# Fewer unread products in steps 11 to 16, and a last expert result that is split over two engines and two queues

### Which function is being tuned?

```python
h = tok(x, conv_w, conv_b, gamma, beta, dense_w, dense_b)     # 16x16 patches, layer norm, dense
n = layernorm(h)
q, k, v = (heads(n @ w.T + b) for ...)                        # 8 heads of 16
out = ((q @ k.T) / sqrt(16) * decay) @ v
h = h + silu(n @ wg.T + bg) * out
n = layernorm(h)
top_scores, top_idx = top_k(sigmoid(n @ gate_w.T), 2)
y = (silu(buf @ w1) * (buf @ w3)) @ w2                        # 64 experts, up to 256 rows each
h = h + silu(n @ sw1) * (n @ sw3) @ sw2 + sum(y[chosen] * weight)
```

### Which lines change?

In steps 11 to 16 the first of the two unread products of a step is no longer issued, and in step 16 the extra one (the third) isn't either; steps 17 to 20 keep all three, and the twelve products after the loop stay. The last group's result is copied out of PSUM in two halves, one (experts 0 and 2 of the four) by VectorE and stored by SyncE's queue, the other (experts 1 and 3) by ScalarE and stored by ScalarE's queue. GpSimd waits for the last stores last, behind the waits for earlier ones.

```diff
+        LATE = NB - OVER
 ...
-            for q in range(OVER + 1, NB):
+            for q in range(OVER + 1, NB - 1):
                 sp.wait_ge(ys_ready, q + 1)
                 sp.dma_start(first_blocks(group(q)), ys[:, q % NY]).then_inc(put_late, 16)
+            sp.wait_ge(ys_ready, NB)
+            sp.dma_start(first_blocks(NEG - 1)[:, 0::PE_EX], ys[:, (NB - 1) % NY, 0::PE_EX]).then_inc(put_late, 16)
 ...
             def idle_product(i, n):
-                if i == NT - TG - 1 and n == 0:
+                if i == NT - TG - 1:
                     pe.wait_ge(yT_ready, NG)
                 nc.tensor.matmul(CONV[:, 0:2 * P], W[:, 0], W[:, 1:3], start=True, stop=True)
 ...
                 if g >= NG:
-                    return idle_product(i, n)
+                    if n == 1 or i > NT:
+                        idle_product(i, n)
+                    return
 ...
-                if i >= NT:
+                if i > NT:
                     idle_product(i, 2)
 ...
                 with pe.If(more > n):
+                    pe.wait_ge(odd_ready, 1)
 ...
+            z = (NB - 1) % NY
+            act.wait_ge(ey_ps, NB)
+            act.wait_ge(put[z], 16 * stores(NB - 1))
+            act.wait_ge(put_over, 16 * EG)
+            nc.scalar.activation(ys[:, z, 1::PE_EX], Y[(NB - 1) % 2][:, 1, 0:EG // PE_EX * P].rearrange(
+                "p (q n) -> p q n", n=P), ACT.Copy).then_inc(odd_ready, 1)
+            act.wait_ge(odd_ready, 1)
+            act.dma_start(first_blocks(NEG - 1)[:, 1::PE_EX], ys[:, z, 1::PE_EX]).then_inc(put_late, 16)
             for p in range(NS):
                 shared_gate(p)
 ...
                 half = EG // PE_EX * P
+                if q == NB - 1:
+                    nc.vector.tensor_copy(ys[:, z, 0::PE_EX], Y[u][:, 0, 0:half].rearrange("p (q n) -> p q n", n=P)
+                                          ).then_inc(ys_ready, 1)
+                    return
 ...
-            pool.wait_ge(put_over, 16 * EG)
-            pool.wait_ge(put_late, 16 * (NB - 1 - OVER))
+            pool.wait_ge(conv_ps, NG)
             for z in range(NY):
                 pool.wait_ge(put[z], 16 * stores(NY * NB + z))
-            pool.wait_ge(conv_ps, NG)
+            pool.wait_ge(put_over, 16 * EG)
+            pool.wait_ge(put_late, 16 * LATE)
             for t in range(NT):
                 for k in range(TOPK):
                     pool.indirect_dma_start(
```

More of the change, by code:

```diff
@@ L254, in tower @@
         pr_in = [sem(f"pr_in{n}") for n in range(NT)]
+        odd_ready = sem("odd_ready")
         fin_ready, stored = sem("fin_ready"), sem("stored")
@@ L1004, in evac_out @@
                 if q >= NB:
-                    dve.wait_ge(put_late, 16 * (NB - 1 - OVER))
+                    dve.wait_ge(put_late, 16 * LATE)
                 if q >= NB or q == OVER + NY:
```

### What does the profiler show before the change?

How to read it: one execution, slowest core, us unless ns; L and a number is a source line. 1 busy time by engine, 2 the same in 40 slices (tenths; PEclk the granted TensorE clock), 3 DMA queues, 4 the chain that set the end, 5 groups by cost and what they waited for, 6 DMA issues and landing times.

```text
span 220.7 us, 4621 instructions
## 1 busy us (share of the span) xinstructions
PE 167.7 (76%) x1492; PEld 117.6 (53%) x1492; DVE 126.4 (57%) x459; ACT 88.8 (40%) x261; POOL 96.8 (44%) x129
## 2 busy tenths in 40 slices
PE   0878999999999999999995969999996555510000
PEld 0324556666666667776653858888884333300000
DVE  2334534577777788877787805776766232239321
ACT  2002386667666777777621025655551101000000
POOL 4002411145455556566666401233310377777760
PEclk9999999999999999999999979999999999995555
DMA  6999999999999974401010195989436111124330
GB/s 232 398 305 357 279 330 421 420 415 359 391 333 311 293 216 121 120 28 36 27 34 25 52 282 154 268 267 298 121 94 195 39 54 56 48 64 135 103 83 24
DMA packets 29358, 42.96 MB, mean 195 GB/s; under 512 B 2897, under 2 KB 21521, under 8 KB 28049
## 3 DMA queue, kind: packets, MB, share of 16 engines
q1 hardware_dynamic: 26320, 35.27, 48.2%
q0 software_dynamic: 3008, 7.34, 11.2%
HBM read 24.45 MB, written 18.15 MB: 193 GB/s over the span
## 4 chain that ended last, share of the span: by engine, by line
PE 55%; POOL 17%; DMA 10%; issue 8%; DVE 3%; ACT 2%; SPq 2%; POOLq 1%; DVEq 0%
POOL X L1114 13%; PE conv_counts L426 8%; PE bank L601 7%; PE scores L491 7%; DMA WE<-we 5%; PE bank L593 5%; PE scores L480 4%; PE bank L466 3%; PE conv_counts L548 3%; PE scores L614 3%; PE bank L436 3%; POOL expert_rows L1086 2%; PE conv_counts L614 2%; PE bank L458 2%; DMA expert_rows<-ys 2%
## 5 line engine op out<-in xcount | busy, mean ns | idle before, releaser
L1114 POOL DMA_INDIRECT X<-expert_rows,slots x32 | 30.7, 959 | 22.3 <-DMA expert_rows<-ys 12.9
L1086 POOL DMA_INDIRECT expert_rows<-xrow,slots x32 | 32.3, 1008 | 18.2 <-POOL RS L1074 10.7
L426 PE MATMUL conv_counts<-X,W 128*128 128x512 f32 x48 | 26.2, 647 | 7.5 <-DVE W L803 6.4
L712 ACT ACTIVATE qm<-bank,bqm,C 128x128 f32<-128x128 f32 x64 | 24.1, 460 | 5.0 <-PE bank L459 5.0
L995 DVE TENSOR_TENSOR hT<-bank,gs 64x256 f32<-64x256 f32 x34 | 14.5, 427 | 14.8 <-ACT gs L772 14.5
L1102 POOL DMA_DIRECT2D expert_rows<-ys x12 | 9.1, 761 | 27.3 <-DVE ys L1009 27.3
L491 PEld LDWEIGHTS scores<-vg,ST 64*64 64x64 f32 x512 | 16.2, 134 | 9.1 <-issue 9.1
L548 PE MATMUL conv_counts<-W 128*128 128x256 f32 x74 | 20.6, 390 | 0.0
L1073 POOL TENSOR_TENSOR VE<-MV,EPS 128x3 f32<-128x3 f32 x20 | 4.0, 199 | 33.1 <-ACT ysq L669 18.2
L1074 POOL TENSOR_TENSOR RS<-VE,mhalf 128x3 f32<-128x3 f32 x20 | 17.7, 885 | 1.7 <-POOL VE L1073 0.2
L764 ACT ACTIVATE xbT<-bank 128x512 f32<-128x512 f32 x17 | 10.2, 597 | 20.2 <-PE bank L593 20.2
(11 more groups left out here) (131 smaller groups left out, 345.7 us busy)
## 6 DMA issues: line engine op xcount, KB each, us to landing
expert_rows<-EW SPq DMA_DIRECT2D x16, 512.0 KB, 9.4
X<-xp SPq DMA_DIRECT2D x12, 512.0 KB, 8.6
xb<-expert_rows SPq DMA_DIRECT2D x16, 256.0 KB, 4.0
expert_rows<-ys POOLq DMA_DIRECT2D x12, 256.0 KB, 3.3
expert_rows<-EW SPq DMA_DIRECT2D x2, 1024.0 KB
EW<-w SPq DMA_DIRECT2D x4, 512.0 KB, 4.1
EW<-wp SPq DMA_DIRECT2D x3, 640.0 KB, 6.6
XE<-xe SPq DMA_DIRECT2D x4, 384.0 KB, 10.6
```

The source lines that it names most:

```text
L426: mm = nc.tensor.matmul(CONV[:, :], w, x, start=(j == 0), stop=(j == NCH + 1))
L712: nc.scalar.activation(qm[:, t % 2, m], QK[:, 0:P], ACT.Identity, bias=bqm[:, m:m + 1], scale=head[:, m:m + 1])
L1086: pool.indirect_dma_start(buf, bass.IndirectOffsetOnAxis(ap=slots[:, k, t:t + 1], axis=0), xrow[:, t % XR], None).then_inc(sent[t % XR], 16)
L1114: pool.indirect_dma_start(pr[:, t, k], None, buf, bass.IndirectOffsetOnAxis(ap=slots[:, k, t:t + 1], axis=0)).then_inc(pr_in[t], 16)
```

### What were the times without the change?

| what | value |
| --- | --- |
| time, median of 3 runs | 223.01 us (222.73 to 223.15) |
| the profiled execution's own time | 222.55 us |
| its span | 220.7 us |
| granted TensorE clock, mean | 0.941 of full speed |
| busy: PE, DVE, ACT, POOL | 167.7, 126.4, 88.8, 96.8 us |
| unread products (L548), 74 matmul instructions | 20.6 us busy |
| gathers at the end (L1114), 32 | 30.7 us busy |

### Did it help?

New time over old: 0.985, so faster.

The changed kernel takes 220.09 us (median) against 223.1 us for the kernel before in the same comparison; the ratio is 0.985, with a 95% interval from 0.982 to 0.989. That is 3.3 us, between 2.6 and 4.1 us. The ratio leaves out executions in the chip's slower state, while the medians, 3.0 us apart, include some. The profiled execution of the changed kernel took 221.0 us, with a span of 219.1 us and a mean granted clock of 0.945.

The account below looks back on a forecast made before the run. TensorE's chain of waits was taken to bound steps 11 to 16, with VectorE close behind and ScalarE next in step 16. From 223.0 us, 2.2 (steps), 0.3 (copy and store) and 0.2 (waits) came off: 220.3 us, range 219.2 to 221.6.

Parts of the forecast that it names:

- first step: Loop steps 11 to 16: unread products stand in TensorE's chain of waits; removing them gives 2.4 us, 2.2 after friction.
- each of steps 11 to 15: Each can shorten by about 0.4 us before VectorE sets its length; five such steps give 2.0 us.
- Step 16: Loop step losing two unread products, 0.43 and 0.51 us of TensorE; expected to shorten by about 0.4 us.
- the limit that the prediction named for this step: In step 16, ScalarE's normalised rows should be the next limit, leaving a gain of about 0.4 us.
- The step on the last store: End of kernel: halved copy frees about 0.3 us, store queues behind others; 0.3 us counted for copy and store together.
- The step on GpSimd's order of waits: Before the first gather: 0.2 of the 0.80 us goes, for waits that GpSimd passes earlier.
- The way to a slower time: TensorE loses full clock in these steps or at the expert groups' start: about 223.9 us; chance of slower 0.04.

Follow-up runs that it names:

- the kernel with nineteen narrow products: Changed kernel, its twelve unread products after the loop replaced by nineteen narrower ones of the same total columns; ratio 0.983 (0.970 to 0.995) to the kernel before.

### Why the prediction came out right, and where its steps were wrong

The main cause of the measured gain (ratio 0.985, or 3.3 us of 223.1 us) is the unread products that TensorE no longer runs in steps 11 to 16 of the loop. They gave it in two ways: the steps became 2.37 us shorter, and a load of TensorE's instructions moved out of the last store, which became about 1.3 us shorter. With the products alone taken out the ratio was 0.982 (0.974 to 0.990); with the split copy, the two stores and the new order of waits alone it was 1.002 (0.998 to 1.006). In the traces the stretch from the attention products of step 10 to those of step 17 takes 36.02 us with the products and 33.65 us without them, to within 0.01 us in every kernel that was tried.

The predicted time was 220.3 us, and 220.09 us were measured. Its first step was right: the products ahead of the attention products stood on the chain of waits (the work that ended last, followed back from the end), and of the 2.2 to 2.4 us that were to come back 2.37 us did. That the sum came so near is in part luck: it put 0.5 us on the end of the kernel, by changes that gave nothing, and left out the instruction load.

The prediction gave about 0.4 us to each of steps 11 to 15, because VectorE idled only 0.41 us in a step. They gave 0.55, 0.26, 0.44, 0.43 and 0.44 us, 2.12 us for the 2.0 us predicted, and VectorE's idle time ahead of the gating in step 14 is gone. That VectorE now sets the length of a step is not shown: where a step gave 0.43 to 0.44 us, the product's whole time, the chain of the changed kernel still runs through TensorE. Where one gave less, TensorE's second transposition took longer (0.28 instead of 0.11 us for the step that gave 0.26 us).

Step 16 was to bring about 0.4 us, by its extra product and the one ahead of the attention products. The one ahead gave 0.25 us, and the extra one nothing: putting it back left the two steps from 15 to 17 at 9.81 us, to the hundredth. Its 0.51 us had hidden waits for VectorE's gating and for ScalarE's normalised rows, the limit that the prediction named for this step. The earlier steps gave a little more than predicted, so the sum held.

The step on the last store had its reason right and its size wrong. It said that the store queues behind earlier ones and that a second queue moves no fewer bytes, and counted 0.3 us for copy and store together. The queueing is there: with the products alone taken out, the DMA engines moved 0.67 MB between the issue of the last store and its landing, and the store itself has 0.26 MB. So the split gave not even the 0.3 us: copy and store took 0.70 + 2.77 = 3.47 us with one engine copying and one store, 0.44 + 3.03 = 3.47 us with two engines copying and one store, and 0.44 + 3.04 us with both split. The 0.26 us that the copy is shorter come back as a longer store.

Yet copy and store together are 1.29 us shorter than before (0.70 + 4.07 us). What had made the store long was a 16 KB load of instructions: about 0.9 us on one of the DMA engines in the middle of the store, after which one engine trailed alone at 13 to 26 GB/s. With the split and all products the load took 1.50 us of an engine, and the store 4.61 us. That load follows TensorE's program. With all products it lay between 169 and 171 us of the trace; with six fewer (the extra one of step 16 put back) it came between 180 and 182 us; with seven fewer, between 191 and 193 us where only the products differ. When only the products after the loop were made fewer and wider in the kernel before, it came between 183 and 185 us, the store landed in 2.80 us, and the ratio was 0.987 (0.976 to 0.998). So the gain at the end was a side effect of the changed program, and this was not in the prediction at all.

The Trainium skill, Runtime: NRT & Kernel Launch, section Instruction fetch mechanics, says that an engine's instructions are refilled in 16 KiB blocks of 256 through a DMA queue of its own, and calls the cost of crossing a block mostly hidden. The packet size agrees. The cost was hidden from TensorE here (in the kernel before, a pair of tiles of the shared experts took 3.36 us with the load among them and without it), and not from the store that it met.

The step on GpSimd's order of waits was wrong: 0.2 of the 0.80 us before the first gather were to go, and 0.80 us stayed. That time isn't spent on the waits that were moved.

The way to a slower time, a clock that falls for lack of products, did not come about in the steps: the granted clock there is 1.00 (2.4 GHz) in both traces. At the start of the expert groups (four experts' blocks at a time, behind the steps) lower clocks were seen with all products (0.67 from 130 to 135 us in the kernel before) and without (0.57 from 129 to 132 us with the products alone taken out), and in the changed kernel's trace it stayed at 1.00; they don't go with the change.

The traces' parts (2.37 us in the steps and 1.26 us from the last copy to the first gather, 3.6 us) lie within the interval of the measured gain (2.6 to 4.1 us).

### What carries over to other kernels?

A product that is there only to keep an engine busy costs its time where the chain runs through that engine, and nothing where it fills a wait; the chain's rows tell which. The next engine's idle time was a fair guess of the gain here (0.41 us, against 0.43 to 0.44 us in three steps). Before splitting a last transfer over engines and queues, look at how many bytes are still ahead of it, at which DMA engine finishes last and at what else it carried: if it is an instruction load, a change to the program ahead of that place can move it away, or into another transfer. When an edit removes instructions, compare the instruction queue's packets in the two traces before any gain at a distant place is put down to the edit beside it.

### What did the runs show that was not expected?

Removing seven products (28 instructions, weight loads counted) early in TensorE's program moved one instruction load by 22 us, from about 170 to about 192 us, out of a store that it had lengthened by about 1.3 us. Splitting the copy over two engines did not make the last store land sooner: the 0.26 us came back as queueing behind the stores before it.

In the profiled execution of the kernel with nineteen narrow products the last copy waited for its buffer, TensorE stood still for 1.76 us behind it, and its clock then stayed at 0.50 (1.2 GHz) until its work ended. This is a stretch of that execution; the columns are busy time of PE, PEld, DVE, ACT and POOL with counts, then granted clock, DMA share and GB/s:

```profile
174.00:190.00 16.00, 10.77 (x29) 7.01 (x28) 2.97 (x7) 1.15 (x3) 12.04 (x14) 0.50 0.21 54
```

A pair of tiles of the shared experts took 4.8 us there, where it took 3.36 us at full clock in the kernel before, and that work, which ends long before the last gather in the other traces, then ended the chain. The other executions of that kernel kept a mean clock of 0.928 to 0.949.
